# An LM tower block: narrower routing work, and the second picks' rows added to the residual by accumulating transfers

### Which function is being tuned?

```python
h = _L0_tok_ref(x, mask, W3, W5, W7, ln_gamma, ln_beta)
h = h + _L0_attn_ref(_layernorm(h), Wq, Wk, Wv, Wo, Wg)
...
def _L0_ffn_ref(x, router_w, w_gate, w_up, w_down, ws_gate, ws_up, ws_down, sg_w, sg_b):
    probs = jax.nn.softmax(x @ router_w, axis=-1)
    gates, idx = jax.lax.top_k(probs, 2)
    gates = gates / jnp.sum(gates, axis=-1, keepdims=True)
    ...
    shared = jax.nn.silu(x @ ws_gate) * (x @ ws_up) @ ws_down
    alpha = jax.nn.sigmoid(x @ sg_w + sg_b)
    return alpha * shared + (1.0 - alpha) * routed
...
h = h + _L0_ffn_ref(_layernorm(h), ...)
```

### What does the change do?

The ones matrix and a triangle `behind` (the given triangle less one) become float32r operands, made on VectorE; the picks are float32r; the counts are laid out by expert, then tile. The sums over the tiles and over the experts are each one `tensor_tensor_scan` in place of a row of shifted adds; `fresh` holds 0 where a new expert begins and 1 elsewhere. The router multiplies the high and low weights side by side (64 columns) in three matmuls; 64 rows are turned instead of 32, and VectorE adds the two halves as it reads them. The last group's second `divide` stands ahead of a normalisation, and one part of a shared product ahead of the last turns. At the end only the first picks' rows are loaded into `back`; the second picks' rows are added to `h` by four transfers of GpSimd with an add. VectorE's adds of `back`, four instead of eight, stand behind the last hidden product and wait for both transfers of their group.

```diff
@@ -92,7 +92,10 @@
         spare = count[:, P + 2 * TILES + EXPERTS + SLOTS:]
-        ones = sb("ones", [P, P])
+
+        ones = sb("ones", [P, P], F32R)
+        behind = sb("behind", [P, P], F32R)
+        fresh = sb("fresh", [P, EXPERTS, TILES])
         raw_r = sb("raw_r", [P, 2, ROUTER])
@@ -153,14 +156,14 @@
         ratio = sb("ratio", [P, TILES])
-        pick = sb("pick", [P, 2, TILES, EXPERTS])
+        pick = sb("pick", [P, 2, TILES, EXPERTS], F32R)
         best = sb("best", [P, 2, TILES, 1])
...
         alpha = sb("alpha", [P, 2, TILES])
-        run = sb("run", [P, 2, EXPERTS + TILES, EXPERTS])
+        run = sb("run", [P, EXPERTS, TILES])
         wide = sb("wide", [P, EXPERTS, TILES])
@@ -178,11 +181,11 @@
 
-        lgT = ys[0:ROUTER, :, :, :].rearrange("p a b c -> p (a b c)")[:, 0:2 * GN].rearrange("p (a n) -> p a n", a=2)
+        lgT = ys[0:2 * ROUTER, :, :, :].rearrange("p a b c -> p (a b c)")[:, 0:2 * GN].rearrange("p (a n) -> p a n", a=2)
         at_slot = xs[0:1, :, :, :].rearrange("p a b c -> p (a b c)")[:, 0:SLOTS * EXPERTS].rearrange(
...
 
-        back = [wgu[:, k, 0:TILES * D].bitcast(F32).rearrange("p (t d) -> p t d", d=D) for k in range(2)]
+        back = wgu[:, 0, 0:TILES * D].bitcast(F32).rearrange("p (t d) -> p t d", d=D)
 
@@ -249,6 +252,7 @@
         s_cnt = sem("s_cnt")
+        s_ones = sem("s_ones")
         s_pos = sem("s_pos")
@@ -278,8 +282,9 @@
         s_gate = sem("s_gate")
-        s_back = [[sem(f"s_back{g}{k}") for k in range(2)] for g in range(GROUPS)]
+        s_back = [sem(f"s_back{g}") for g in range(GROUPS)]
         s_sum = sem("s_sum")
+        s_acc = [sem(f"s_acc{g}") for g in range(GROUPS)]
         s_out = sem("s_out")
@@ -315,6 +320,9 @@
             return gt[:, bass.ds(g % 2, 1), t, :]
+
+        def routed_rows(k):
+            return routed[1 + k * TILES * P:1 + (k + 1) * TILES * P, :].rearrange("(p t) d -> p t d", t=TILES)
 
@@ -384,14 +392,12 @@
             for g in range(GROUPS):
-                for k in range(2):
-                    rows = routed[1 + k * TILES * P:1 + (k + 1) * TILES * P, :].rearrange("(p t) d -> p t d", t=TILES)
-                    sp.dma_start(back[k][:, g * GT:(g + 1) * GT, :],
-                                 rows[:, g * GT:(g + 1) * GT, :]).then_inc(s_back[g][k], 16)
+                sp.dma_start(back[:, g * GT:(g + 1) * GT, :],
+                             routed_rows(0)[:, g * GT:(g + 1) * GT, :]).then_inc(s_back[g], 16)
 
...
             for a, b in parts:
-                sp.wait_ge(s_sum, 2 * ((b - 1) // GT) + 2)
+                sp.wait_ge(s_sum, (b - 1) // GT + 1)
                 sp.wait_ge(s_shr, b)
@@ -449,7 +455,9 @@
             pool.memset(vp[:, :, :, HD:HD + 1], 1.0).then_inc(s_const, 1)
-            pool.memset(ones[:, :], 1.0).then_inc(s_const, 1)
+
+            pool.memset(fresh[:, :, 1:], 1.0).then_inc(s_const, 1)
+            pool.memset(fresh[:, :, 0:1], 0.0).then_inc(s_const, 1)
 
@@ -487,6 +495,14 @@
             store(ROUNDS - 1, 0)
+
+
+            for odd in range(2):
+                pool.wait_ge(s_st[odd], 16 * LANES * ((ROUNDS + 1 - odd) // 2))
+            pool.wait_ge(s_shr, 3 * GT)
+            for g in range(GROUPS):
+                pool.dma_start(h[:, g * GT:(g + 1) * GT, :], routed_rows(1)[:, g * GT:(g + 1) * GT, :],
+                               accum_op=ALU.add).then_inc(s_acc[g], 16)
 
@@ -576,7 +592,7 @@
             high(0)
-            act.wait_ge(s_const, 4)
+            act.wait_ge(s_const, 3)
             for g in range(GROUPS - 1):
@@ -589,7 +605,7 @@
                     act.wait_ge(s_lg, g - 1)
-                act.activation(lgT[:, g % 2, :], bank[6][0:ROUTER, :], ACT.Copy).then_inc(s_lgc, 1)
+                act.activation(lgT[:, g % 2, :], bank[6][0:2 * ROUTER, :], ACT.Copy).then_inc(s_lgc, 1)
 
@@ -774,9 +790,10 @@
                 dve.wait_ge(s_lg, g + 1)
-                dve.tensor_copy(lg[:, g * GT:(g + 1) * GT, :],
-                                bank[7][:, 0:GT * ROUTER].rearrange("p (t c) -> p t c", t=GT)[:, :, 0:EXPERTS + 1]
-                                ).then_inc(s_lgv, 1)
+                dve.tensor_reduce(lg[:, g * GT:(g + 1) * GT, :],
+                                  bank[7][:, 0:2 * GT * ROUTER].rearrange("p (t a c) -> p t c a", t=GT,
+                                                                          a=2)[:, :, 0:EXPERTS + 1, :],
+                                  AX.X, ALU.add).then_inc(s_lgv, 1)
 
@@ -857,13 +874,14 @@
             low(0)
-            dve.wait_ge(s_const, 4)
             scaled_by_gamma(1)
...
                               ALU.add).then_inc(s_first, 1)
+            dve.tensor_scalar(ones[:, :], below, 0.0, 1.0, ALU.mult, ALU.add).then_inc(s_ones, 1)
+            dve.tensor_scalar(behind[:, :], below, 1.0, None, ALU.subtract).then_inc(s_ones, 1)
             dve.wait_ge(s_first, 1)
@@ -872,8 +890,8 @@
             low3(0)
+            divide(GROUPS - 1, 1)
             normed3(2)
-            divide(GROUPS - 1, 1)
             low3(1)
@@ -881,7 +899,6 @@
             logits(0)
-            dve.memset(run[:, :, :, :], 0.0).then_inc(s_clear, 1)
             dve.memset(ends[:, :, :], 0.0).then_inc(s_clear, 1)
@@ -918,32 +935,31 @@
             dve.wait_ge(s_pick, 1)
-            step(dve.scalar_tensor_tensor(out=rest[:, :, :], in0=pick[:, 0, :, :], scalar=-1.5e38,
+            step(dve.scalar_tensor_tensor(out=rest[:, :, :], in0=pick[:, 0, :, :].bitcast(F32), scalar=-1.5e38,
                                           in1=lg[:, :, 0:EXPERTS], op0=ALU.mult, op1=ALU.add))
...
 
-            dve.wait_ge(s_clear, 3)
+            dve.wait_ge(s_clear, 2)
+            dve.wait_ge(s_const, 5)
             dve.wait_ge(s_cnt, 1)
-            step(dve.tensor_copy(run[:, 0, EXPERTS:, :], bank[1][:, 0:P].rearrange("p (t e) -> p t e", t=TILES)))
-            for n, d in enumerate((1, 2, 4, 8)):
-                a, b = n % 2, 1 - n % 2
-                step(dve.tensor_tensor(run[:, b, EXPERTS:, :], run[:, a, EXPERTS:, :],
-                                       run[:, a, EXPERTS - d:EXPERTS - d + TILES, :], ALU.add))
-            total = run[:, 0, EXPERTS + TILES - 1, :]
+
+            step(dve.tensor_tensor_scan(run[:, :, :].rearrange("p e t -> p (e t)"),
+                                        fresh[:, :, :].rearrange("p e t -> p (e t)"), bank[1][:, 0:P], 0.0,
+                                        ALU.mult, ALU.add))
+            total = run[:, :, TILES - 1]
             shared_hidden(0, 3)
...
 
-            step(dve.tensor_tensor(tmp[:, :, :], bank[0][:, 0:P].rearrange("p (t e) -> p t e", t=TILES),
-                                   run[:, 0, EXPERTS - 1:EXPERTS - 1 + TILES, :], ALU.add))
+            step(dve.tensor_tensor(tmp[:, :, :], bank[0][:, 0:P].rearrange("p (e t) -> p t e", t=TILES),
+                                   run[:, :, :].rearrange("p e t -> p t e"), ALU.add))
             step(dve.tensor_reduce(ends[:, 0, 4:], wide[:, :, :], AX.X, ALU.add))
-            for n, d in enumerate((1, 2, 4)):
-                a, b = n % 2, 1 - n % 2
-                step(dve.tensor_tensor(ends[:, b, 4:], ends[:, a, 4:], ends[:, a, 4 - d:4 - d + EXPERTS], ALU.add))
+            step(dve.tensor_tensor_scan(ends[:, 1, 4:], fresh[:, 0, 1:1 + EXPERTS], ends[:, 0, 4:], 0.0,
+                                        ALU.mult, ALU.add))
 
@@ -960,7 +976,7 @@
             for k in range(2):
-                step(dve.tensor_tensor(tmp2[:, :, :], tmp[:, :, :], pick[:, k, :, :], ALU.mult))
+                step(dve.tensor_tensor(tmp2[:, :, :], tmp[:, :, :], pick[:, k, :, :].bitcast(F32), ALU.mult))
                 step(dve.tensor_reduce(pos_f[:, k, :], tmp2[:, :, :], AX.X, ALU.add))
@@ -1082,20 +1098,17 @@
                 tiles = slice(g * GT, (g + 1) * GT)
-                for k in range(2):
-                    dve.wait_ge(s_back[g][k], 16)
-                    if k:
-                        dve.wait_ge(s_sum, 2 * g + 1)
-                    dve.tensor_tensor(h[:, tiles, :], back[k][:, tiles, :], h[:, tiles, :], ALU.add).then_inc(s_sum, 1)
+                dve.wait_ge(s_back[g], 16)
+                dve.wait_ge(s_acc[g], 16)
+                dve.tensor_tensor(h[:, tiles, :], back[:, tiles, :], h[:, tiles, :], ALU.add).then_inc(s_sum, 1)
 
...
                     results(ROUNDS - 1, 0)
-                if m >= HTILES - 3:
-                    add_routed(m - HTILES + 3)
-            add_routed(GROUPS - 1)
-            dve.wait_ge(s_sum, 2 * GROUPS)
+            for g in range(GROUPS):
+                add_routed(g)
+            dve.wait_ge(s_sum, GROUPS)
             add_shared(3, (0, 1), 8)
@@ -1212,22 +1225,25 @@
                 wait(pe, s_lgc, g)
-                for k, (x, w) in enumerate(pieces(x3t, wr, slice(0, ROUTER), slice(g * GN, (g + 1) * GN))):
-                    mm = pe.matmul(bank[6][0:ROUTER, :], w, x, start=k == 0, stop=k == 4)
+
+                for k, (a, b) in enumerate(((0, 0), (1, 0), (2, 2))):
```

(15 more changed lines are left out.)

### What did one profiled run look like?

One profiled execution on the slowest core, in us unless ns is written; L12 is line 12 of the kernel. 1 busy time (PEld: TensorE's weight loads), 2 busy tenths in 40 slices (PEclk: granted clock), 3 DMA queues, 4 the chain that ended last, 5 costly groups with the idle time before them and its releaser, 6 DMA issues.

```text
span 283.4 us, 5191 instructions
## 1 busy us (share of the span) xinstructions
PE 266.9 (94%) x1622; PEld 238.7 (84%) x1622; DVE 192.5 (68%) x562; ACT 141.4 (50%) x321; POOL 120.8 (43%) x136
## 2 busy tenths in 40 slices
PE   1679999999999997999999999899999999999996
PEld 1658888998898896667998988799999999998875
DVE  1899897687467697758437322166888888886286
ACT  3519948838828834426313102135766766764210
POOL 0340664445444680100477777300555555556300
PEclk9999999999999999999999999999999999999999
DMA  4519994005006006000024222332334334212396
GB/s 135 187 24 311 257 191 131 0 10 160 1 2 167 0 2 250 1 3 0 28 82 127 73 71 86 92 87 65 95 101 122 116 100 127 71 59 69 112 348 251
DMA packets 20798, 29.16 MB, mean 103 GB/s; under 512 B 3031, under 2 KB 15402, under 8 KB 20774
## 3 DMA queue, kind: packets, MB, share of 16 engines
q1 hardware_dynamic: 17256, 21.76, 27.1%
q0 software_dynamic: 3408, 7.02, 7.2%
q10 hardware_dynamic: 110, 0.08, 0.1%
HBM read 16.38 MB, written 12.46 MB: 102 GB/s over the span
## 4 chain that ended last, share of the span: by engine, by line
PE 62%; DVE 12%; POOL 9%; issue 8%; DMA 5%; ACT 2%; POOLq 1%; SPq 0%; DVEq 0%; ACTq 0%
PE bank L1380 12%; POOL sorted_x L473 8%; PE bank L1180 7%; PE bank L1187 6%; PE bank L1155 4%; PE bank L1259 4%; PE bank L1139 4%; PE bank L1197 4%; PE bank L1401 3%; PE bank L1153 2%; PE bank L1399 2%; PE bank L1242 2%; PE bank L1371 2%; PE bank L1387 2%; PE bank L1373 2%
## 5 line engine op out<-in xcount | busy, mean ns | idle before, releaser
L1242 PE MATMUL bank<-x3t,wgu 128*128 128x512 f32 x240 | 58.8, 399 | 0.0
L482 POOL DMA_INDIRECT routed<-ys,dest x39 | 37.9, 972 | 47.1 <-DVE ys L1052 39.2
L1242 PEld LDWEIGHTS bank<-x3t,wgu 128*128 128x128 f32 x240 | 44.6, 188 | 10.3
L473 POOL DMA_INDIRECT sorted_x<-x,pos x32 | 32.6, 1017 | 29.6 <-DVE pos L965 20.2
L598 ACT ACTIVATE sg<-bank 128x512 f32<-128x512 f32 x24 | 14.3, 597 | 50.3 <-PE bank L1242 50.2
L783 DVE TENSOR_TENSOR hid<-bank,sg 128x512 f32<-128x512 f32 x24 | 16.6, 690 | 28.8 <-ACT sg L598 20.9
L1259 PE MATMUL bank<-wsdn,hid 128*128 128x192 f32 x192 | 32.4, 326 | 0.6 <-DVE hid L783 0.6
L1259 PEld LDWEIGHTS bank<-wsdn,hid 128*128 128x128 f32 x192 | 31.4, 190 | 1.3 <-issue 1.0
L409 POOL TENSOR_TENSOR rstd<-var_eps,half_neg 128x4 f32<-128x4 f32 x12 | 12.8, 1066 | 41.4 <-DVE var_eps L689 41.3
L422 POOL TENSOR_TENSOR wgu<-stage,wgu 128x768 fp32r<-128x768 f32 x12 | 22.0, 1854 | 10.0 <-DVE xt L718 9.8
L1380 PE MATMUL bank<-wgu,xst_even 128*128 x105 | 21.6, 347 | 0.0
(11 more groups left out here) (158 smaller groups left out, 551.2 us busy)
## 6 DMA issues: line engine op xcount, KB each, us to landing
stage<-w_gu_dram SPq DMA_DIRECT2D x12, 384.0 KB, 3.4
sorted_x<-zero SPq DMA_DIRECT2D x1, 3783.0 KB, 21.8
xs<-sorted_x SPq DMA_DIRECT2D x39, 97.0 KB, 1.9
wgu<-routed SPq DMA_DIRECT2D x8, 384.0 KB, 6.3
stage<-w_dn_dram SPq DMA_DIRECT2D x4, 384.0 KB, 4.7
out_dram<-h SPq DMA_DIRECT2D x3, 384.0 KB, 4.9
ids<-windows_dram SPq DMA_DIRECT2D x4, 198.0 KB
routed<-ys,dest POOLq DMA_INDIRECT x39
```

Source lines behind the costliest of these rows:

```text
L473: pool.indirect_dma_start(out=sorted_x, out_offset=bass.IndirectOffsetOnAxis(ap=pos[:, k, t:t + 1].bitcast(U32), axis=0), in_=x3[:, t, :], ...
L482: pool.indirect_dma_start(out=routed, out_offset=bass.IndirectOffsetOnAxis(ap=dest[:, odd, j:j + 1].bitcast(U32), axis=0), in_=ys[:, odd, ...
L1242: mm = pe.matmul(bank[2 + 2 * (m % 2) + k][:, :], w, x, start=n == 0, stop=n == 4)
```

### How long did it take before?

| What | us |
|---|---|
| time, median of 3 runs | 285.24 (284.92 to 286.95) |
| the profiled execution's own time | 285.31 |
| its span | 283.4 |
| TensorE busy | 266.9 (94%) |
| VectorE busy | 192.5 (68%) |
| ScalarE busy | 141.4 (50%) |
| GpSimd busy | 120.8 (43%) |
| results loaded into `back`: 8 transfers of 384 KB, median from issue to landing | 6.3 |
| last stores of the output: 4 transfers of 96 KB, median from issue to landing | 2.0 |
| TensorE busy from 138 to 181 us (43 us) | 43.00 |
| TensorE busy from 186 to 256 us (70 us) | 70.00 |
| granted TensorE clock, mean, as a share of full speed | 1.00 |

### What was expected?

TensorE was taken to bound the time almost throughout; 1.0 us from routing plus 0.57 us at the end gave 1.6 us, less a little for late landings: 283.8 us, 8 in 10 between 281.3 and 288.5 us.

### Did it help?

Slower: a run takes 2.4% more time than it did.

The changed kernel takes 292.25 us (median of 4 runs, 291.24 to 293.48), the kernel before took 285.08 us beside it (4 runs, 284.92 to 286.95). The ratio is 1.0235, with a 95% interval of 1.0196 to 1.0274: 7 us slower.

The account below looks back on a forecast made before the run.

Parts of the forecast that it names:

- 1.0 us in the routing: Router calls and scans: TensorE's 1.9 us saving counted as 0.9 us, most of VectorE's saving absorbed; sum 1.0 us.
- 0.57 us at the end: Last down product: hidden products no longer queue behind four of VectorE's eight adds, so its 0.57 us wait goes.
- I estimate 11 for the new mix: End transfers: 1.5 MB plain plus 1.5 MB accumulated estimated to take 11 us, barely hidden.
- The room: Time for the end transfers, from load issue at 266.38 to 280.64 us less 2.0 us for last add: some 11 us.
- a rival: End: accumulating transfers run one behind the other, about 4 us each, kernel about 289.5 us; slower by over 1% given 0.22.
- three matmuls in place of five: Router calls: about 0.23 us a step from 1.34 us a group, so four calls lose 1.9 us of TensorE.
- longer waits for VectorE: Before the second transposes and last router call, earlier TensorE arrival only lengthens waits; 0.9 of 1.9 us counted.
- GpSimd's scatters into `sorted_x`: After the routing: 32 scatters in a row on GpSimd start 1.0 us earlier.
- TensorE's wait ahead of the first round: Before the first round: the 0.94 us stall of TensorE stays as it is, since both sides move alike.

### Why was the prediction wrong?

The forecast was 283.8 us, 1.6 us faster, from two gains: 1.0 us in the routing and 0.57 us at the end. The kernel took 292.25 us against 285.08.

The main cause is the accumulating end, 4.4 us of the 7.2. With it alone in the kernel before, the time was 289.73 us against 285.29. A transfer that adds into SBUF cost the DMA engines about twice what a plain one of the same size costs (9.2 against 4.7 us of all 16 engines for the same 1.87 MB on GpSimd's queue, with and without the add). It shares those engines with the plain loads and the output's stores. So the last of the four landed at 284.8 us of the span, 3.5 us after TensorE's last matmul, and the last add, the four shared adds and the stores came behind it; before, TensorE's last matmul set the end.

- The step that failed: the transfers at the end were taken to be hidden behind TensorE's last product ("I estimate 11 for the new mix", in us from the first load's issue to the last landing). It was 284.8 - 267.8 = 17 us. The estimate took an added byte to be little dearer than a loaded one. With the plain loads left out it was 11.4 us from the first accumulating issue. The room was put at 11 us; from the forecast's own numbers it is 280.64 - 266.38 - 2.0 = 12.3 us, so the slip isn't what failed.
- The forecast named a rival (each accumulating transfer takes 4 us, one behind the other, the last lands near 283 us, the kernel takes 289.5 us); it had the right kind of cause. The size differs: the first took 8.1 us and the next 2.5 to 3.0 us each, and the stretch began 1.5 us late.
- The wait of 0.57 us ahead of the last product was said to go, and it went: the last product starts with no wait, 0.73 us later than in the kernel before, where the matmuls ahead of it start 1.46 us later. Nothing came of it, because TensorE no longer set the end.
- The routing was said to give 1.0 us and cost 2.8 us: with the old end and all the rest of the change the kernel took 288.05 us against 285.29. What was missed are two small VectorE operations that make the new matrices, not counted at all. One of them ran beside GpSimd's subtraction of the weights' low parts and took 1.86 us instead of 0.22; TensorE then waited 1.9 us. With the two moved to a place where GpSimd is idle, and nothing else changed, the kernel took 284.58 us, 3.5 us less; put alone into the kernel before, two such operations made it 288.92 us against 285.25. Among executions with a mean granted clock of 0.999 or more, both come to 2.1 us (286.65 to 284.58, and 285.25 to 287.4); the rest goes with a lower clock in some executions.
- The forecast said that three matmuls in place of five shorten each router call, and that longer waits for VectorE eat part of it. That holds in the rows: a call went from 1.34 to 0.91 us, and TensorE's waits ahead of the second turns and the last call grew from 0.31 and 0.16 to 1.47 and 1.30 us, so much of the gain was eaten. With the misplaced operations moved and the old end, the routing part gave 0.67 us of median (interval 0.9969 to 1.0001), against 1.0 forecast; the interval just includes no gain. In its profile GpSimd's scatters into `sorted_x` do start 1.1 us earlier (136.88 against 137.99 us), as forecast. Then TensorE's wait ahead of the first round grows from 0.94 to 1.12 us, where it was said to stay, and 0.6 us are lost within the rounds.
- The forecast doesn't mention that the last `divide` moved ahead of the normalisation, so it put that at nothing. The four normalising operations behind it took 2.83 us before, beside GpSimd's subtractions, and 1.24 us after them. Over that stretch TensorE's lag behind the kernel before fell by 0.7 us, from 1.76 to 1.07; that the move won it back is read from these rows and not shown, as no run takes the move away alone.

The Trainium skill, SBUF — State Buffer, section "Who interferes with whom", says that VectorE and GpSimd share one pair of ports, that a single-source VectorE operation such as `tensor_scalar` in a two-port mode needs that pair, and that the one that comes second "fully blocks (not throttle)". The traces agree: 0.22 against 1.86 us for one shape, ending within 0.2 us of a GpSimd instruction, and 0.22 us for both operations where GpSimd was idle. That it is this lock is an inference: no run here takes the mode away.

The Trainium skill, DMA: Bandwidth & Descriptors, section "Rules for kernel authors", says that an accumulating transfer "reads its destination and writes it later". An extra read of each destination byte fits a doubled cost, but no run here looks into the engines.

### What stays open

The clock. In one trace (the accumulating transfers without the plain loads) the granted clock fell to its lower level behind TensorE's 1.9 us wait, and the router's turns some 25 us later came 1.3 us later than in a trace with the same wait at the full clock. Every execution has its mean granted clock on record. With the misplaced operations and the old end, 6 of 10 were at 0.988 to 0.994 (287.5 to 289.5 us) and 4 at 0.999 or 1.000 (286.2 to 288.5 us); with the operations moved, all 11 were at 0.999 or 1.000 (284.1 to 286.3 us); with two such operations in the kernel before, 3 of 5 were at 0.993 or 0.994. So the misplaced operations and a lower clock go together. Where the clock fell in the unprofiled executions isn't recorded, and in the one trace of the kernel before with the two operations it fell ahead of them, so the cause isn't shown.

Also open are the 0.6 us that TensorE lost within the rounds. In all five traces with the changed routing, and in none of the three with the old one, the same two rounds are 0.3 us longer each with the same work: in each of them two of the down matmuls (an expert's last product) take 0.43 to 0.44 instead of 0.34 us. It isn't settled why.

### What carries over to other kernels?

Adding in a DMA frees an arithmetic engine and spends the DMA engines: here 1.57 MB with an add cost nearly as much as 3.15 MB without. Ask whether they have that room ahead of the end; here they had not, and VectorE's four spared adds of 1 us each had been hidden behind TensorE. Before putting even a tiny VectorE operation on the path to TensorE, look at what GpSimd does at that moment: here it cost the rest of GpSimd's instruction, 1.86 us, and not its own 0.22 us. Price every new line of a diff, set-up work too.

### What was not expected of the hardware?

A 128 x 16 VectorE write of 16 numbers a row took 1.74 us in the kernel before, and four normalising operations 2.83 us instead of 1.24, both beside GpSimd; so the same loss was there before the change. And a wait of 1.9 us, short beside the 280 us around it, was followed in one trace by three windows of 2 us with a lowered granted clock (0.83, 0.50, 0.82), though not in the traces of the four other kernels with a wait of 1.9 us at that place.
